# Conditioned residual block with top-k mask, attention and GRU: weighting in a staggered order, search bounds on ScalarE, W_hh prepared at the last attention, later masks made one attention ahead

### What is the reference?

```python
# stage 0: the 5120 largest of 262144 weighted values of each matrix become 1
adj = f * c[:, None, :] * softmax(x) / sqrt(512);  diagonal of adj = -inf
x = x + one_hot_of(top_k(adj.reshape(4, -1), 5120))
# stage 1: attention, 16 heads of 32
scale, shift = split(c @ W_emb + b_emb)
xn = rms_norm(x) * g_norm * (1 + scale) + shift
q, k, v = heads(xn @ W_qkv);  q, k = rms_norm(q) * g_q, rms_norm(k) * g_k
o = softmax(q @ k.T * 32 ** -0.5) @ v;  x = x + o + o @ W_out
# stage 2: GRU over 512 steps, initial state c
h = gru_cell(h, x[:, t], W_ih, W_hh, b_ih, b_hh);  x = x + hs
# stage 3: each row of x is sampled at the columns that c gives (linear)
x = x + sampled(x, (c + 1) * 0.5 * 511)
```

### Which lines change?

The weighting takes the row maxima of the next matrix before it weights the one ahead, and the sign masks of matrices 0 to 2 are made between. The small vectors are loaded as 68 rows and transposed once by TensorE; the embedding's matmuls run behind the search. The bound is kept doubled and centred, so that ScalarE makes it from the sign of count plus shift and one multiply-add; VectorE takes no count. W_hh is loaded once the last mask is added, its maxima are taken at the head of attention 3, and its high part (ScalarE), low part (VectorE) and the high part's copy to its place (GpSimd) are made between the tiles of that preparation. The mask of matrix b + 1 is completed in the preparation of attention b, its row scales at the end of it.

```diff
 def sp_program(e, k):
     s = k.sem
     e.dma_start(k.x[:, 0], k.d_x[0].rearrange("(t p) d -> p t d", p=P)).then_inc(s["x_in0"], 16)
+    e.dma_start(k.cond_rows.rearrange("p b d -> p (b d)"),
+                k.d_cond.rearrange("b d -> (b d)").partition_broadcast(P)).then_inc(s["cond_in"], 16)
     for b in range(1, B):
         e.dma_start(k.x[:, b], k.d_x[b].rearrange("(t p) d -> p t d", p=P)).then_inc(s[f"x_in{b}"], 16)
...
-    for c in range(NC):
-        e.dma_start(k.w_hh_raw[c], k.d_w_hh[c * P:(c + 1) * P]).then_inc(s["w_hh_in"], 16)
...
+    e.wait_ge(s["masked"], NT * B)
+    for c in range(NC):
+        e.dma_start(k.w_hh_raw[:, c], k.d_w_hh[c * P:(c + 1) * P]).then_inc(s["w_hh_in"], 16)
     e.wait_ge(s["stack_turned"], 2 * TURNS * B)
     e.wait_ge(s["pv"], 2 * NC * (B - 1))
+    e.wait_ge(s["w_kept"], NC)
...
+    e.wait_ge(s["prepared"], 3)
+    e.partition_all_reduce(k.absmax[:], k.most[:], P, bass.bass_isa.ReduceOp.max).then_inc(s["absmax"], 1)
...
+    pool_mask(e, k, 0)
     for b in range(B):
-        for t in range(NT):
-            e.wait_ge(s["taken"], 4 * b + t + 1)
-            e.wait_ge(s["prefix"], 2 * (4 * b + t) + 1)
-            e.tensor_tensor(k.x[:, b, t], k.x[:, b, t], k.taken[:, t], ALU.add).then_inc(s["masked"], 1)
-
-    for b in range(B):
+        if b == B - 1:
+            e.wait_ge(s["hh_most"], NC + 1)
+            e.partition_all_reduce(k.hh[0][:], k.hh_chunk_most[:, NC:], P, bass.bass_isa.ReduceOp.max).then_inc(s["absmax"], 1)
         for t in range(NT):
             pool_keys(e, k, b, t)
+            if t == 1 and b + 1 < B:
+                pool_mask(e, k, b + 1)
+            if t and b == B - 1:
+                for c in WEIGHT_CHUNKS[t]:
+                    pool_keep_weights(e, k, c)
...
+def pool_mask(e, k, b):
+    s = k.sem
+    for t in range(NT):
+        e.wait_ge(s["taken"], 4 * b + t + 1)
+        e.wait_ge(s["prefix"], 2 * (4 * b + t) + 1)
+        e.tensor_tensor(k.x[:, b, t], k.x[:, b, t], k.eq[:, t], ALU.add).then_inc(s["masked"], 1)
+
+
+def pool_keep_weights(e, k, c):
+    s = k.sem
+    e.wait_ge(s["w_low"], c + 1)
+    e.tensor_copy(k.w16[:, c, 1].rearrange("p a n -> p (a n)"), k.w_kept[:, c]).then_inc(s["w_kept"], 1)
...
 def act_program(e, k):
     s = k.sem
...
+    rows = {"cond": k.d_cond.rearrange("b (k p) -> (b k) p", p=P), "fside": k.d_fside.rearrange("b (t p) o -> (b t) (p o)", p=P),
+            "b_emb": k.d_b_emb.rearrange("(k p) -> k p", p=P), "g_norm": k.d_g_norm.rearrange("(k p) -> k p", p=P),
+            "b_ih": k.d_b_ih.rearrange("(k p) -> k p", p=P), "b_hh": k.d_b_hh.rearrange("(k p) -> k p", p=P)}
+    for name, at, n in VECTORS:
+        e.dma_start(k.vec_rows[at:at + n], rows[name]).then_inc(s["side_in"], 16)
+    e.dma_start(k.g_q[:], k.d_g_q.partition_broadcast(P)).then_inc(s["small_in"], 16)
+    e.dma_start(k.g_k[:], k.d_g_k.partition_broadcast(P)).then_inc(s["small_in"], 16)
+    e.wait_ge(s["vec"], 1)
+    e.activation(k.vec[:], k.bank(7, VEC_ROWS), ACT.Copy).then_inc(s["vec"], 1)
...
 def act_search(e, k):
     s = k.sem
     for n in range(COUNTS):
-        act_copy_sum(e, k, n)
...
+        b = n % B
+        e.wait_ge(s["mask_summed"], n + 1)
+        e.activation(k.counts[:, b:b + 1], k.bank(b, 2)[:, 0:1], ACT.Copy).then_inc(s["sum_copied"], 1)
+        if n:
+            act_bound(e, k, n - 1)
+        act_way(e, k, n)
+    act_bound(e, k, COUNTS - 1)
+
+
+def act_way(e, k, n):
+    s = k.sem
+    kind, _, b = count_kind(n)
+    col = slice(b, b + 1)
+    count = k.bank(b, 4)[:, 2:3]
+    if kind == "sign":
+        return
+    e.wait_ge(s["counted"], n + 1)
+    if n == FIRST_HIGH:
+        e.wait_ge(s["ranked"], 6)
+    if kind == "above":
+        e.activation(k.low_shift[:, col], count, ACT.Identity, bias=k.shift[:, col]).then_inc(s["signed"], 1)
+        return
+    shift = k.shift if kind == "high" else k.low_shift
+    if n == FIRST_LOW:
+        e.wait_ge(s["signed"], FIRST_LOW - FIRST_HIGH)
+    e.activation(k.way[:, col], count, ACT.Sign, bias=shift[:, col]).then_inc(s["signed"], 1)
+
+
+def act_bound(e, k, n):
+    s = k.sem
+    kind, i, b = count_kind(n)
+    col = slice(b, b + 1)
+    if kind == "sign" or kind == "above":
+        return
+    e.wait_ge(s["signed"], n - FIRST_HIGH + 1)
+    old = k.ones[:, 0:1] if kind == "low" and i == 0 else k.bound[:, col]
+    e.activation(k.bound[:, col], old, ACT.Identity, scale=2.0, bias=k.way[:, col]).then_inc(s["bound"], 1)
+
+
+def act_high_weights(e, k, c):
+    s = k.sem
+    if c == 0:
+        e.wait_ge(s["hh_scale"], 5)
+    e.activation(k.w_kept[:, c], k.w_hh_raw[:, c], ACT.Copy, scale=k.hh[2][:]).then_inc(s["w_high"], 1)
 
...
         act_take_projected(e, k, b, t)
-        if b == 0:
-            act_row_scales(e, k, t)
+        if b == B - 1:
+            for c in WEIGHT_CHUNKS[t]:
+                act_high_weights(e, k, c)
...
 def dve_program(e, k):
     s = k.sem
...
+    dve_row_max(e, k, 0)
+    dve_prepare(e, k)
+    dve_row_max(e, k, 1)
+    dve_weights(e, k, 0)
+    dve_row_max(e, k, 2)
+    dve_weights(e, k, 1)
+    dve_row_max(e, k, 3)
+    dve_weights(e, k, 2)
+    dve_mask(e, k, 0)
+    dve_mask(e, k, 1)
+    dve_weights(e, k, 3)
+    dve_mask(e, k, 2)
     e.wait_ge(s["diagonal"], 4 * B)
     e.tensor_copy(k.keys[:, B - 1, PER // 2:], k.halves[B - 1][:, PER // 2:, 1]).then_inc(s["keys_dve"], 1)
-
-    dve_prepare(e, k)
+    e.wait_ge(s["keys_dve"], 1)
+    dve_mask(e, k, 3)
     dve_search(e, k)
     e.memset(k.earlier[:, :, 0:1], 0.0).then_inc(s["quota"], 1)
-    dve_finish_mask(e, k, 0)
+    dve_mask_equal(e, k, 0)
+    dve_mask_prefix(e, k, 0)
+    dve_mask_quota(e, k, 0)
+    dve_mask_taken(e, k, 0)
+    dve_scales(e, k)
...
+def dve_row_max(e, k, b):
+    s = k.sem
+    e.wait_ge(s[f"x_in{b}"], 16)
+    e.tensor_reduce(k.neg_max[:, b], k.x[:, b], AX.X, ALU.max, negate=True).then_inc(s["row_max"], 1)
+
+
+def dve_weights(e, k, b):
+    s = k.sem
+    e.wait_ge(s["exp_rows"], 4 * (b + 1))
+    e.reciprocal(k.row_scale[:, b], k.total[:, b]).then_inc(s["weighted"], 1)
+    e.wait_ge(s["weighted"], 6 * b + 1)
+    e.scalar_tensor_tensor(k.row_scale[:, b], k.row_scale[:, b], float(S) ** -0.5, k.fside[:, b],
+                           ALU.mult, ALU.mult).then_inc(s["weighted"], 1)
+    e.wait_ge(s["weighted"], 6 * b + 2)
+    if b == 0:
+        e.wait_ge(s["cond_in"], 16)
+    for t in range(NT):
+        e.scalar_tensor_tensor(k.v[:, b, t], k.v[:, b, t], k.row_scale[:, b, t:t + 1], k.cond_rows[:, b],
+                               ALU.mult, ALU.mult).then_inc(s["weighted"], 1)
...
+def dve_scales(e, k):
+    s = k.sem
+    done = s["prepared"]
+    e.wait_ge(s["sums"], 1)
+    e.tensor_tensor(k.emb[:], k.bank(7, 2 * NC, B), k.b_emb.unsqueeze(2).broadcast_to([P, 2 * NC, B]), ALU.add).then_inc(done, 1)
+    e.wait_ge(done, 14)
+    e.tensor_scalar(k.col_scale[:], k.emb[:, :NC], 1.0, None, ALU.add).then_inc(done, 1)
+    e.wait_ge(done, 15)
+    e.tensor_tensor(k.col_scale[:], k.col_scale[:], k.g_norm.unsqueeze(2).broadcast_to([P, NC, B]), ALU.mult).then_inc(done, 1)
...
+def dve_hh_scale(e, k):
+    s = k.sem
     e.wait_ge(s["w_hh_in"], 64)
     for c in range(NC):
...
+        e.tensor_reduce(k.hh_chunk_most[:, c:c + 1], k.w_hh_raw[:, c], AX.X, ALU.max, apply_absolute_value=True).then_inc(s["hh_most"], 1)
+    e.wait_ge(s["hh_most"], NC)
+    e.tensor_reduce(k.hh_chunk_most[:, NC:], k.hh_chunk_most[:, :NC], AX.X, ALU.max).then_inc(s["hh_most"], 1)
+    dve_scale_of(e, k, k.hh, "hh_scale", 2)
+    e.wait_ge(s["hh_scale"], 5)
+    e.tensor_scalar(k.gate_scale[:], k.hh[2][:], k.h_scale[:], None, ALU.mult).then_inc(s["hh_scale"], 1)
+    e.tensor_scalar(k.gate_unscale[:], k.hh[3][:], k.h_unscale[:], None, ALU.mult).then_inc(s["hh_scale"], 1)
+    e.wait_ge(s["hh_scale"], 7)
...
 def dve_search(e, k):
     s = k.sem
...
     dve_rank(e, k)
     for n in range(FIRST_HIGH, COUNTS):
-        if n >= FIRST_HIGH + 3:
-            dve_take_count(e, k, n - 3)
         dve_mask(e, k, n)
-        i, odd = divmod(n - 2 * FIRST_HIGH - 3, 2)
-        if odd == 0 and 0 <= i < NC * GATES:
-            dve_low_weights(e, k, *divmod(i, GATES))
-    for n in range(COUNTS - 3, COUNTS):
-        dve_take_count(e, k, n)
...
-def dve_take_count(e, k, n):
...
+def dve_low_weights(e, k, c):
+    s = k.sem
+    e.wait_ge(s["w_high"], c + 1)
+    e.scalar_tensor_tensor(k.w16[:, c, 0].rearrange("p a n -> p (a n)"), k.w_hh_raw[:, c], k.hh[2][:], k.w_kept[:, c],
+                           ALU.mult, ALU.subtract).then_inc(s["w_low"], 1)
...
+def dve_mask_prefix(e, k, b):
+    s = k.sem
     for t in range(NT):
-        e.scalar_tensor_tensor(k.x[:, b, t], k.side[:, b, t], 0.0, k.x[:, b, t], ALU.is_gt, ALU.add).then_inc(s["prefix"], 1)
-        e.tensor_tensor_scan(k.prefix[:, t], k.eq[:, t], k.zeros, 0.0, ALU.add, ALU.add).then_inc(s["prefix"], 1)
+        e.scalar_tensor_tensor(k.x[:, b, t], k.side[b][:, t], 0.0, k.x[:, b, t], ALU.is_gt, ALU.add).then_inc(s["prefix"], 1)
```

(154 more changed lines are left out.)

169 lines of the change are left out of this document (32 added, 137 removed).

### What does the profiler show before the change?

The page is one execution under the profiler, slowest core; times in us unless marked ns, Lnnn a source line. Parts: engine busy times, 40 slices in busy tenths (PEclk is TensorE's granted clock), DMA queues, the critical chain, the costliest instruction groups (busy, mean ns, idle before and its releaser), DMA issues. The chain is left out here.

```text
span 2575.6 us, 139739 instructions
## 1 busy us (share of the span) xinstructions
PE 2264.0 (88%) x58516; PEld 1928.8 (75%) x58516; DVE 1877.2 (73%) x8659; ACT 1276.6 (50%) x5568; POOL 526.3 (20%) x2217
## 2 busy tenths in 40 slices
PE   2563689789797889999899999999999999999998
PEld 2552355454454469889899999999999999999996
DVE  5997684683855957887778777777777767777776
ACT  3542484583754744444444544444444444444443
POOL 1002100100101423333322222222222222222221
PEclk9998799899898999999999999999999999999999
DMA  6000000000001000000000000000000000000000
GB/s 230 2 3 1 0 1 1 0 2 1 1 1 49 1 18 5 5 5 5 5 5 5 9 5 9 9 5 9 9 5 9 5 9 9 5 9 9 5 13 20
DMA packets 17205, 32.08 MB, mean 12 GB/s; under 512 B 9664, under 2 KB 9664, under 8 KB 16320
## 3 DMA queue, kind: packets, MB, share of 16 engines
q1 hardware_dynamic: 14320, 22.08, 2.4%
q10 hardware_dynamic: 2256, 1.06, 0.2%
HBM read 18.94 MB, written 4.19 MB: 9 GB/s over the span
## 5 line engine op out<-in xcount | busy, mean ns | idle before, releaser
L1720 PE MATMUL psum<-parts1A,region_w_hh 128*128 128x40 f16 x12288 | 433.1, 179 | 18.7 <-DVE parts1A L1390 12.0
L1720 PE MATMUL psum<-parts0A,region_w_hh 128*128 128x40 f16 x12288 | 434.1, 179 | 16.7 <-DVE parts0A L1390 10.0
L1720 PE MATMUL psum<-parts0B,region_w_hh 128*128 128x40 f16 x12288 | 435.8, 179 | 8.6 <-issue 2.9
L1720 PE MATMUL psum<-parts1B,region_w_hh 128*128 128x40 f16 x12288 | 434.1, 179 | 7.8 <-DVE parts1B L1390 1.9
L1720 PEld LDWEIGHTS psum<-parts1A,region_w_hh 128*128 128x128 f16 x12288 | 373.3, 96 | 29.8 <-DVE parts1A L1390 18.6
L1720 PEld LDWEIGHTS psum<-parts0A,region_w_hh 128*128 128x128 f16 x12288 | 373.2, 96 | 25.7 <-DVE parts0A L1390 14.8
L792 ACT ACTIVATE mixA<-rzA 128x8 f32<-128x8 f32 x512 | 111.0, 217 | 565.5 <-DVE rzA L1342 565.5
L1720 PEld LDWEIGHTS psum<-parts0B,region_w_hh 128*128 128x128 f16 x12288 | 364.4, 96 | 28.6 <-issue 7.5
L1720 PEld LDWEIGHTS psum<-parts1B,region_w_hh 128*128 128x128 f16 x12288 | 362.9, 96 | 26.0 <-DVE parts1B L1390 10.5
L1342 DVE TENSOR_REDUCE rzA<-psum 128x8 f32<-128x32 f32 x512 | 97.6, 191 | 189.3 <-PE psum L1720 179.6
L485 POOL TENSOR_TENSOR addA<-zA,lineA 128x8 f32<-128x8 f32 x512 | 104.5, 204 | 592.5 <-ACT zA L799 592.5
(11 more groups left out here) (257 smaller groups left out, 4047.3 us busy)
## 6 DMA issues: line engine op xcount, KB each, us to landing
region_rows<-in_x_dram SPq DMA_DIRECT2D x4, 1024.0 KB, 12.4
out_dram<-region_w_b SPq DMA_DIRECT2D x16, 256.0 KB, 2.0
region_w_a<-in_L_cond_W_qkv_dram SPq DMA_DIRECT2D x1, 3072.0 KB, 20.0
region_rows<-in_L_cond_W_ih_dram SPq DMA_DIRECT2D x1, 3072.0 KB, 10.8
region_cols<-in_L_cond_W_emb_dram SPq DMA_DIRECT2D x1, 2048.0 KB, 12.8
region_scratch<-in_L_cond_W_hh_dram SPq DMA_DIRECT2D x2, 768.0 KB, 6.2
region_cond<-in_cond_dram ACTq DMA_DIRECT2D x1, 1024.0 KB, 6.4
region_w_out<-in_L_cond_W_out_dram SPq DMA_DIRECT2D x1, 1024.0 KB, 22.1
```

Source lines behind the costliest of these rows:

```text
L1720: made = e.matmul(k.slots(bank)[:, :, ch, :, 0:2], k.w16[:, part, 2 * read + c, 6 * half + 2 * "rzn".index(g) + ch], k.parts[now][read][:, ...
```

### How long did it take before?

| what | us |
|---|---|
| median of 3 runs (2561.53 to 2564.81) | 2564.22 |
| profiled execution's own time / its span | 2577.34 / 2575.6 |
| busy: TensorE 2264.0, VectorE 1877.2, ScalarE 1276.6, GpSimd 526.3 | |
| first matrix's rows have landed, VectorE begins | 9.53 |
| VectorE's last share of the keys begins, then the preparation (first operation 48.51) | 47.90 |
| maxima of W_hh's four chunks, end of the preparation | 48.91 to 55.66, 58.66 |
| embedding, 64 matmuls | 13.79 from 38.42 |
| one mask against a bound on VectorE; taking one bound there | 0.74; 0.22 |
| ScalarE's base of the next bound; its copy of a sum | 0.38; 0.17 |
| low part of W_hh, one block of twelve on VectorE | 0.74 |
| first sign of matrix 0 against the pivot ends, VectorE continues | 194.95 |
| mask 1 at the head of attention 0: equals begin, taken begins, next mask's equals begin | 223.62, 235.89, 240.54 |
| mask 2 and 3, equals begin | 240.54, 256.28 |
| four tiles of taken on VectorE; their addition on GpSimd | 4.53; 5.8 |
| TensorE's projections of tile 1 in attention 0 begin | 260.45 |

### Faster or slower?

New time over old: 0.9827, so faster.

| | before | after |
|---|---|---|
| median, us | 2562.88 (4 runs, 2561.09 to 2564.81) | 2518.67 (4 runs, 2515.22 to 2521.63) |
| ratio | | 0.9827, 95% interval 0.9810 to 0.9844 |
| span of the profiled execution | 2575.6 | 2519.9 |

What follows compares the result with a forecast made beforehand. The recurrence, bound by TensorE from about 930 us, keeps its operations; the gain lies in the stretches ahead. 24 + 9 + 28 - 10 - 8 = 43 us, so 2564 - 43 = 2521 us, range 2506 to 2541.

Steps and rivals of the forecast that it cites:

- Start: Ahead of the search: filled waits, smaller moved preparation and no side wait, less what waits for transposed vectors, gain 24 us.
- The staggered order: At the start, VectorE's weighting: staggering row maxima and weights fills waits of about 3 us, 12 us in all.
- The preparation: At the start, 10 us of preparation ahead of the sign masks shrinks and moves into a gap, gain 10 us.
- the side transfer's wait: At the start, VectorE's wait of 4.23 us for the small side transfer goes, gain 4 us.
- Search: Halvings of the count: W_hh's twelve low parts (8.9 us) leave VectorE, taken as full as TensorE; gain 9 us.
- the bound's move: In the search, taking the bound (0.22 us) off VectorE gains little, as TensorE and ScalarE pass the sum.
- Attention 0: Only mask 1 stays ahead; VectorE reaches the first projection about 36 us sooner, less 4.5 us, capped: gain 28 us.
- The cap: In attention 0, TensorE's late projections limit the gain from VectorE's earlier arrival to 28 us.
- Attentions 1 and 2: Each gets 17 us of mask work, partly in VectorE's idle stretches behind TensorE; 5 us given back each.
- Attention 3: Gets the maxima and low parts of W_hh, 16 us of VectorE; 8 us given back.
- The other side: ScalarE's sign and bound lengthen 124 search rounds by 0.4 us (50 us), later attentions pay in full: 2575 us; slower 0.02.
- The 13.8 us of embedding matmuls: Behind the search: the embedding's matmuls, 13.8 us, just fit beside the signs and prefixes.

### Why was the prediction right?

The forecast was 2521 us, 43 us of gain, in a range of 2506 to 2541; the kernel takes 2518.67 us, 44.2 us less. The main cause is that VectorE no longer completes the masks of matrices 1 to 3 ahead of the norms of attention 0, but works there on that of matrix 1 alone: with the three put back there the kernel took 2546.23 us, 27.6 us more, and attention 0 went from 157.2 to 191.4 us. The shorter start brings another 23.8 us, the search 5.4, attentions 1 and 2 give 6 back and attention 3 gives 12.2. These seven stages add up to 46.2 us in the two traces; the medians differ by 44.2.

**Start, forecast 24 us, measured 23.8.** The staggered order's own share was put at 12 us, four waits of about 3; it is 8.7 (with the weighting in serial order the first mask against a bound came at 49.0 instead of 40.3 us), since the first matrix's wait is filled by the preparation in either order. The preparation was to shrink and move into a gap for 10 us. It held 10.2 us ahead of the sign masks before, 6.75 of them the maxima of W_hh, which now stand in attention 3; its small remainder fits behind the first maximum. With the side transfer's wait (4.2 us) that makes 23.1, and 0.7 us are left open. Matrix 0 also landed 3.1 us earlier, unforeseen, and that brings nothing: with the 1 MB load of the condition issued beside it, it landed as late as before, and the first mask against a bound came at 40.1 us all the same.

**Search, forecast 9 us, measured 5.4: this term was mis-sized.** That the bound's move gains little was right; with the bound back on VectorE in the changed kernel the search took 122.6 instead of 122.3 us. That the split of W_hh is what leaves was right too; the old kernel without it searched in 122.6 instead of 127.7 us. The size was wrong because I took VectorE to be as full as TensorE at 0.88 us a round. VectorE's timeline of before has first a round without a block of W_hh's low part and then two rounds with one block (L982) between them:

```profile
67.85 0.74 DVE L941 TENSOR_SCALAR region_cols<-region_w_b,bound 128x2048 f16<-128x2048 int16 x1
68.59 0.22 DVE L975 SCALAR_TENSOR_TENSOR bound<-psum,rank,base 128x1 f32<-128x1 f32 x1
68.73 0.74 DVE L941 TENSOR_SCALAR region_cols<-region_w_b,bound 128x2048 f16<-128x2048 int16 x1
...
70.93 0.21 DVE L975 SCALAR_TENSOR_TENSOR bound<-psum,rank,base 128x1 f32<-128x1 f32 x1
71.06 0.74 DVE L941 TENSOR_SCALAR region_cols<-region_w_b,bound 128x2048 f16<-128x2048 int16 x1
71.72 0.21 DVE L975 SCALAR_TENSOR_TENSOR bound<-psum,rank,base 128x1 f32<-128x1 f32 x1
71.85 0.74 DVE L941 TENSOR_SCALAR region_cols<-region_w_b,bound 128x2048 f16<-128x2048 int16 x1
72.51 0.74 DVE L982 SCALAR_TENSOR_TENSOR region_w_hh<-region_scratch,w_scale,region_w_hh 128x512 f16<-128x512 f32 x1
73.17 0.21 DVE L975 SCALAR_TENSOR_TENSOR bound<-psum,rank,base 128x1 f32<-128x1 f32 x1
```

Mask and bound stand back to back in both, but part of the round without a block is waiting for the count. In the loaded rounds a mask started 0.66 us before the next operation and the bound 0.13 us before the mask, 0.79 us in all. Two rounds with one block of 0.66 us need 2.24 us instead of 1.76, so twelve of them cost 5.8 us by this working and not 8.9; 5.1 was measured. The kernel without the blocks also lacked ScalarE's high parts (0.71 us each); that VectorE's rows, without a gap over these 2.24 us, set the pace is read from the trace and was not tried apart.

**Attention 0, forecast 28 us, measured 34.7: mis-sized the other way.** I let TensorE's late projections cap the gain at its lost 25 us of waiting and a little more. The cap was wrong, because TensorE still waited for VectorE behind these projections. Its timeline of before, where the second tile's projections and the first transposes of head stacks run:

```profile
260.52 13.41 PE L1484 MATMUL psum<-region_w_a,region_work 128*128 128x512 f32 x24
278.19 1.89 PE L1501 MATMUL psum<-ident,region_work 128*128 128x128 f16 x16 [4.26 <-DVE region_work L1081]
```

These transposes began 53.5 us behind the first projection in the kernel before and 21.2 us behind it in the changed one, 32.3 us sooner. Of these, 25.0 are the start of the second tile's projections, 2.9 their length (the same 24 matmuls took 13.41 us with a granted clock of 0.79 from their start to the transposes, and 10.55 us at 1.00 after), and 4.3 the wait behind them, which is gone. The granted clock was still 0.71 over the next 9 us in the kernel before, and 1.00 there in the changed one. VectorE began the first tile's norms 46.7 us behind the first projection before and 11.0 us after; its head start of 36 us came through almost whole.

**Attentions 1 and 2, forecast 10 us back, measured 6.** I charged 5 us for each, since VectorE had idle stretches behind TensorE to take up the masks. It did; 6 us is the least of what five profiles of this code show (6.0 to 9.4 us), so the 10 were at most 4 us too many. The last step of a mask, where VectorE marks the values taken, was also shorter than in the 17 us that I set in for each: four tiles took 2.64 us there and not 4.53, as GpSimd's additions no longer ran beside them. Most of that came back, as the additions then ran beside the low parts of the head stacks on VectorE (2.33 us for two, 1.38 without). In the Trainium skill, "GPSIMD Engine Reference", section 1 (Specifications), GpSimd's interfaces to SBUF are said to be shared with VectorE, and operations of VectorE with two SBUF inputs contend there. This case agrees: the operation has two such inputs and took 1.20 us on average beside the additions, 0.72 without them.

**Attention 3, forecast 8 us back, measured 12.2.** I charged half of 16 us of VectorE, maxima and low parts of W_hh together. The maxima cost nothing, since two tiles' projections cover them; the parts cost all of it. Without high part, low part and copy attention 3 took 174.25 us, before's time, with the maxima still in place. At the second and third tile the parts hold VectorE for 1.1 us of waiting on ScalarE's high part and 1.8 us of its own for each chunk (one chunk, then two), between a tile's norms and the next step, and TensorE's transposes behind them start 2.8 and 4.5 us late. The matmuls with W_out that follow ran 15.76 us at a granted clock of 0.88 instead of 13.95 at 1.00. The fourth chunk, at the last tile, lies ahead of 8.35 us in which VectorE waits for TensorE. GpSimd's copy of the high part has a share in the delay. It runs beside the stack's low parts, which TensorE's transposes wait for:

```profile
721.62 1.82 DVE L1005 SCALAR_TENSOR_TENSOR region_w_hh<-region_w_hh,hh_scale,region_rows 128x1536 f16<-128x1536 f32 x1 [1.11 <-ACT region_rows L588]
...
726.30 2.64 DVE L1112 TENSOR_TENSOR region_work<-region_work 128x512 f16<-128x512 f32 x2 [1.12 <-ACT region_work L638]
```

They took 2.64 us at both tiles, and 1.38 us in the kernel without parts and copy. So about 1.3 us of each delay go with the copy; the copy was not left out alone.

**The other side.** That ScalarE, with sign and bound ahead of its next copy, would lengthen each round did not happen: sign and bound take 0.26 and 0.28 us and lie in its wait for the sum, of which 0.16 us is left; the round stayed 0.88 us. The 13.8 us of embedding matmuls behind the search also fit, from the pivot to the first projection it was 32.4 us against 32.9.

The near hit of the sum owes something to chance. The errors were 4 us too much gain in the search and 7 too little in attention 0, up to 4 too much given back in attentions 1 and 2 and up to 4 too little in attention 3, and 3 too much for the order within the start. Most of them offset each other.

### What carries over to other kernels?

Look at what the next stage's engine can start without, and put only that ahead of it: 48 us of VectorE's work on masks for later matrices stood ahead of attention 0's norms, and the 36 us of them that left fitted later for 6 to 9 us. A loop over two engines that pass a value back and forth has its own pace; taking work off a third engine gives nothing until the third is really the slower one, and "no idle time" on its rows doesn't show that it is, since a short operation may wait under the end of a long one. Work placed between the steps of a dependent chain can cost nearly its full length plus its own wait, as the parts of W_hh did at two tiles of attention 3, while work at the head of a stage, under another engine's matmuls, can be free, as their maxima were.

### What was not expected of the hardware?

- A load of 1 MB issued at the same moment as the first matrix (1 MB too), though on another queue, delayed the matrix: VectorE began at 9.5 and 9.8 us, and at 6.5 us when the other load was issued behind it.
- The four-tile operation with two SBUF inputs on VectorE took 4.53 us beside GpSimd's additions and 2.64 us when those came later; the stack's low parts then bore it instead (2.33 us for two, 1.38 without), and took 2.64 us beside GpSimd's copy of W_hh's high part.
- ScalarE's operations on one column took 0.17 us as a copy from PSUM, 0.28 us with a constant scale and a bias column, and 0.38 us with scale and bias both columns.
- Between executions of the same instructions the recurrence took 1626 to 1649 us in eight profiles, at a granted clock of 1.00 over nearly all of it in two of them. What makes the difference stays open.
